# First chunk's query and key transposes, maxima and negation issued one token tile sooner in the last projection chunk of a routed-experts attention stage

## The edit

In the last projection chunk TensorE transposes chunk 0's queries and keys before token tile 0 and not after it, makes the first two maxima's scores after tile 1, and those of the last two after tile 2 and so before tile 3. ScalarE copies them out after its products of tile 0, and VectorE splits them before tile 1, takes the first two maxima before tile 2, and the last two with the negation before tile 3. `maximum_rows` and the transposes of chunk 1 stay behind tile 3.

```diff
@@ TensorE
                 pe.wait_ge(sem("lg_copied", s), after(C0 + CHUNKS - 1))
+                prep(0, 0)
                 project(CHUNKS - 1, 1, 0)
-                prep(0, 0)
                 project(CHUNKS - 1, 1, 1)
-                project(CHUNKS - 1, 1, 2)
                 maximum(0, 0)
                 maximum(0, 1)
-                project(CHUNKS - 1, 1, 3)
+                project(CHUNKS - 1, 1, 2)
                 maximum(0, 2)
                 maximum(0, 3)
+                project(CHUNKS - 1, 1, 3)
                 negated(0, 0)
                 prep(1, 0)
@@ ScalarE
-                        if not ahead and t == 1:
+                        if not ahead and t == 0:
                             prep(0, 0)
@@ VectorE
                 combine(CHUNKS - 1, 1, 0)
+                prep(0, 0)
                 combine(CHUNKS - 1, 1, 1)
-                prep(0, 0)
-                combine(CHUNKS - 1, 1, 2)
                 maximum(0, 0)
                 maximum(0, 1)
-                combine(CHUNKS - 1, 1, 3)
+                combine(CHUNKS - 1, 1, 2)
                 maximum(0, 2)
                 maximum(0, 3)
                 negated(0, 0)
+                combine(CHUNKS - 1, 1, 3)
                 maximum_rows(0, 0)
                 prep(1, 0)
```

## The program it belongs to

```
rw = softmax over the experts that a gate keeps                        # [tokens, 16]
q = einsum('bte,bted->btd', rw, einsum('btc,ecd->bted', h, q_proj))    # 64 wide; k and v alike
scores = einsum('bqd,bkd->bqk', q, k) / sqrt(64), causal
attn = softmax(scores) @ v
out = einsum('bted,edc->btc', attn[:, :, None, :] * rw[..., None], o_proj)
x = x + 0.5 * out
...
```

## Baseline

| | |
|---|---|
| median of 3 runs | 1110.51 us (1109.79 to 1111.07) |
| the profiled execution's own time | 1111.58 us |
| span of its trace | 1109.7 us |
| TensorE matmul busy | 941.4 us, 85% |
| VectorE busy | 758.0 us, 68% |
| ScalarE busy | 490.5 us, 44% |
| GpSimd busy | 336.9 us, 30% |
| mean granted TensorE clock | 0.924 |
| the chain that ended last | PE 72%, DVE 13%, issue 7%, ACT 5% |

### One profiled run, no edit

One profiled execution on the slowest core, in us unless ns is written; L12 is line 12 of the kernel. 1 busy time (PEld: TensorE's weight loads), 2 busy tenths in 40 slices (PEclk: granted clock), 3 DMA queues, 4 the chain that ended last, 5 costly groups with the idle time before them and its releaser, 6 DMA issues.

```text
span 1109.7 us, 15297 instructions
## 1 busy us (share of the span) xinstructions
PE 941.4 (85%) x5062; PEld 743.9 (67%) x5062; DVE 758.0 (68%) x2113; ACT 490.5 (44%) x1060; POOL 336.9 (30%) x358
## 2 busy tenths in 40 slices
PE   2738764737889999999999996979999989999997
PEld 1526532525679999866667665769999966667665
DVE  5576749576868998866467615768989866637633
ACT  2426573426534555543434334625555543343331
POOL 1525550325556666500000001226666510000000
PEclk9968876868979999989999997989999989999999
DMA  6000000000000000042123220000000023223221
GB/s 213 1 0 1 1 1 1 1 0 1 0 1 1 1 1 1 1 128 83 69 88 97 76 68 10 1 1 1 1 1 1 1 79 107 78 77 133 88 84 51
DMA packets 27438, 43.06 MB, mean 39 GB/s; under 512 B 5088, under 2 KB 9184, under 8 KB 27104
## 3 DMA queue, kind: packets, MB, share of 16 engines
q1 hardware_dynamic: 27360, 42.09, 11.9%
HBM read 39.45 MB, written 2.62 MB: 38 GB/s over the span
## 4 chain that ended last, share of the span: by engine, by line
PE 72%; DVE 13%; issue 7%; ACT 5%; DMA 1%; POOL 1%; SPq 0%; DVEq 0%; ACTq 0%
PE PS L740 22%; PE PS L858 11%; PE PS L831 11%; PE PS L795 3%; PE PS L819 3%; PE PS L820 3%; PE PS L635 2%; PE PS L722 2%; PE PS L665 2%; PE PS L586 1%; DVE xn L1361 1%; PE PS L591 1%; PE PS L840 1%; PE PS L650 1%; DVE acc L1606 1%
## 5 line engine op out<-in xcount | busy, mean ns | idle before, releaser
L1132 ACT ACTIVATE prod<-PS,gate_s 128x192 f32<-128x192 f32 x384 | 140.5, 418 | 124.9 <-PE PS L740 120.4
L1606 DVE SCALAR_TENSOR_TENSOR acc<-PS,gate_s,acc 128x192 f32<-128x192 f32 x512 | 187.8, 405 | 7.2 <-PE PS L740 5.5
L740 PE MATMUL PS<-wqkv_h,xt_h 128*128 128x384 f32 x512 | 181.4, 354 | 2.0 <-ACT prod L1132 1.9
L740 PE MATMUL PS<-wqkv_h,xt_l 128*128 128x384 f32 x512 | 174.1, 340 | 0.0
L740 PE MATMUL PS<-wqkv_l,xt_h 128*128 128x384 f32 x512 | 174.0, 340 | 0.0
L1173 ACT ACTIVATE p_t<-PS 128x512 f32<-128x512 f32 (+3 forms) x160 | 83.7, 531 | 186.1 <-PE PS L822 116.3
L858 PEld LDWEIGHTS PS<-late,mx_s 128*128 128x128 f32 x1024 | 132.6, 196 | 36.0 <-issue 29.5
L858 PE MATMUL PS<-late,mx_s 128*128 128x128 f32 x1024 | 138.8, 282 | 7.7 <-DVE X L1682 6.4
L831 PE MATMUL PS<-p_t,qkv 128*65 128x512 f32 (+3 forms) x320 | 143.1, 533 | 0.0
L1642 DVE TENSOR_REDUCE row_max<-PS 128x1 f32<-128x512 f32 (+3 forms) x160 | 93.8, 608 | 58.2 <-PE PS L795 42.6
L740 PEld LDWEIGHTS PS<-wqkv_h,xt_h 128*128 128x128 f32 x512 | 97.3, 190 | 11.7 <-DVE acc L1606 3.7
(11 more groups left out here) (241 smaller groups left out, 1683.6 us busy)
## 6 DMA issues: line engine op xcount, KB each, us to landing
mx_s<-spread SPq DMA_DIRECT2D x256, 128.0 KB, 2.9
out_dram<-X SPq DMA_DIRECT2D x8, 256.0 KB, 2.3
raw<-wqkv_dram SPq DMA_DIRECT2D x1, 1536.0 KB, 6.8
late<-late_dram SPq DMA_DIRECT2D x1, 1024.5 KB, 8.8
early<-early_dram SPq DMA_DIRECT2D x1, 745.5 KB, 4.2
spread<-rw_t SPq DMA_DIRECT2D x16, 32.0 KB, 1.6
raw<-split_dram SPq DMA_DIRECT2D x1, 384.0 KB, 7.7
w_gx<-w_in_dram SPq DMA_DIRECT2D x8, 1.0 KB, 2.5
```

Source lines behind the costliest of these rows:

```text
L740: last = nc.tensor.matmul(bank(4 + g % RING)[:, 0:2 * QKV], x_part[:, par, tok], w_part[:, cols], start=(m == 0), stop=(m == 2))
L1132: nc.scalar.activation(prod[:, t % 2, 2 * m + h, :], bank(4 + g % RING)[:, h * QKV:(h + 1) * QKV], ACT.Copy, scale=gate_s[:, par, t, e:e + ...
L1606: last = v.scalar_tensor_tensor(acc[:, q, h, :], y, weight, acc[:, q, h, :], ALU.mult, ALU.add)
```

## On the chip

New time over old: 0.996, so close to no change.

The changed kernel takes 1105.51 us (median of 18 runs, 1102.58 to 1109.26) against 1110.83 us before (18 runs): a ratio of 0.996, 95% interval 0.9949 to 0.9971. The changed kernel's 18 times lie in two groups of nine, 1102.58 to 1104.59 us and 1106.44 to 1109.26 us, and the median falls in the gap between them; those of the kernel before run from 1108.67 to 1113.97 us.

What follows compares the result with a forecast made beforehand. The prediction took TensorE to bound the projection, with GpSimd's chain deciding the first scores. About 0.6 us net in each of two stages gave 1.2 us, so 1109.3 us, range 1106.8 to 1110.9.

Steps and rivals of the forecast that it cites:

- GpSimd's last add will decide the first scores: End of the projection: with maxima and negation off VectorE's chain, GpSimd's chain, ending 0.67 us sooner before the change, decides.
- The last two maxima push tile 3 by about 0.65 us: Last projection tile: GpSimd's adds come about 0.65 us later, ending near 897.5; first scores start 0.0 to 0.2 us later.
- TensorE's 0.61 us stop behind ScalarE's copies moves and stays: In the projection, TensorE's 0.61 us wait for ScalarE's products moves from before tile 2 to before tile 1.
- The 0.78 us wait for ScalarE's last copy goes: Before the second chunk's maxima: earlier transposes let copies and splits end well ahead, removing a 0.78 us wait.
- the predicted net 0.6 us: Net gain expected in each of two stages, about 0.6 us, together 1.2 us or about 0.1%.
- The low clock stretch will remain: At the handovers the 1.2 GHz stretch was expected to remain, with idle TensorE near 2 us in one piece.
- a shorter one would give 2 to 4 us more: A low clock stretch shorter or absent in either stage would give 2 to 4 us more.
- one worse piece: Idle TensorE in one piece brings the low clock sooner or longer; with PSUM stalls about 1112.5 us; slower: chance 0.08.
- The rival that all of it is clock: From the experiments, at the handovers: most of the gain is clock, since less TensorE idles; no chance given.
- the rival that none is: From the experiments: the gain is the order of the work, and the clock differs by chance; no chance given.

Runs made afterwards that it cites:

- second profile of the kernel before: The kernel before, profiled once more with no edit: 1109.30 us.

## Looking back

### Why the prediction was wrong: the right wait, priced at the wrong clock

The main cause of the gain is that TensorE transposes the second chunk's queries and keys 1.9 us sooner, right behind the last projection tile and not behind a wait of 1.61 us for the negated maxima. ScalarE's four copies and VectorE's split, and with them the second chunk's first maximum, follow 1.9 us sooner too. Holding that one transposition back by 1.4 us in the changed kernel took it from 1105.25 to 1110.16 us, where the kernel before has 1111.06 us on the same chip. Moments below are measured from the end of GpSimd's add for the last tile of the chunk ahead of the last projection chunk, in each experts stage; a sum adds stage 3's and stage 5's moment of the third chunk's spread rows (its negated maxima as VectorE writes them for the scores), behind which every profile takes the same time to the stage's last spread product within 0.2 us.

- **"GpSimd's last add will decide the first scores, since the maxima leave VectorE's chain."** Right. TensorE's wait before the first scores is now 1.91 to 1.95 us and they start 0.1 us behind the end of GpSimd's add.
- **"The last two maxima push tile 3 by about 0.65 us, so the scores start where they did, or 0.2 us later."** Nearly right. GpSimd's add ends 0.35 us later, and the scores start 0.2 us sooner (18.9 against 19.1 us). The step missed that the transposes moved ahead of tile 0 are hidden: tile 1 begins 0.36 us sooner, because TensorE had stops in tile 0 before, the largest in stage 3 from 448.86 to 449.26, where its matmuls otherwise start every 0.18 us.
- **"TensorE's 0.61 us stop behind ScalarE's copies moves and stays."** Right, it is 0.76 and 0.77 us. It costs nothing new of weight.
- **"The 0.78 us wait for ScalarE's last copy goes, and that is its worth."** The wait went, but this is the term that was mis-sized. The row read 0.78 us because TensorE was at half clock and filled 2.2 us with work that takes 1.25 us at full clock (the first scores and the transposed gates). The second profile of the kernel before has both cases: 0.78 us in stage 3 at 1.2 GHz, 1.73 us in stage 5 at 2.4 GHz, and the maximum 2.99 and 2.98 us behind the first score in the two. The copies and the split fixed the maximum at 22.1 us whatever TensorE's clock, 3.8 us behind the transposes at 18.3. The transposes now start at 16.3 to 16.4, and where the clock is high the maximum starts at 20.2 us, again 3.8 us behind them: 1.9 us a stage, not the predicted net 0.6 us. So the copies do not end well ahead of TensorE's need, as the prediction had it; they still decide. Only where the clock fell does TensorE come later itself, at 20.8 and 20.4 us. From the maximum to the third chunk's spread rows it is 28.7 to 28.8 us in either order wherever the clock is 1.00, so all of the 1.9 us comes through. With the idle stretches of both orders filled by unused matmuls, and the clock at 1.00, the sums are 101.7 and 97.9 us: 3.9 us for the two stages from order alone.
- **"The low clock stretch will remain; a shorter one would give 2 to 4 us more."** The likelier case was wrong, and the outcome was named only as a possibility. Before, the clock fell at all four handovers of two profiles, for 6.8, 10.2, 6.8 and 3.4 us by the trace's record of the clock; after, it fell at two of four, for 3.4 us each. The price comes from the kernels with their idle stretches filled: the order of before with the clock so held up is 2.2 us shorter (103.9, the mean of 104.7 and 103.1, against 101.7), the changed order 0.9 us (98.7 against 97.9). So 1.3 us of the gain is clock at the handovers, less than the 2 to 4 us. The idle TensorE does not come in one worse piece, as the prediction feared: 1.9 us and then no more, where it was 1.6 us and then 0.8 to 1.7 us.

The sum by parts: 3.9 us of order and 1.3 us of clock are 5.2 us, and the measured gain is 5.3 us in the first comparison and 5.8 us in the second. The prediction had 1.2 us. That the sum meets the medians so closely is in part luck: what the profiles spend outside the two handovers, in code that was not touched, runs from 1001.6 to 1007.0 us, and the changed kernel's 18 times fall into two groups, around 1103 and 1108 us, with the median in the gap. By the times the split is less clear: with the idle stretches filled the two orders differ by 3.0 us, and the fillers gave 3.8 us to the kernel before and 1.0 us to the changed one, so 2.8 us of 5.8 us would be clock, a part of it behind the handovers. The rival that all of it is clock falls, since with the clock held up in both orders 3.9 us are left by the parts and 3.0 us by the times; the rival that none is falls too, since filling the idle stretches made the kernel before 3.8 us faster with nothing moved to an earlier place.

The Trainium skill ("TensorE: Matmul & The Clock Gate", section "A second HAM failure mode: psum-queue depth-cycling") tells of a kernel in which frequent small idle stretches between groups of matmuls make the clock go back and forth. The traces agree in that no long idle stretch was needed: none at the handover was longer than 2 us, and the clock fell to 0.50 about 1 us behind a stretch of 1.61 us in three of the kernel before's four handovers, and behind 1.61 and 1.73 us in the fourth. That many small ones do it, as in that kernel, no run here shows.

What stays open is a surplus in one pair of kernels. With unused matmuls in the idle stretches of both, the kernel with held-back transposes is 2.9 us longer at the two handovers and 5.1 and 6.3 us slower in two comparisons. In both pairs of profiles 1.2 us of the surplus sits at the end of the last stage, where the low stretch is 6.8 and not 3.4 us long; no run isolates the rest. Without the unused matmuls there is no such surplus: holding the transposes back cost 4.9 us by the times and 5.3 us by the handovers. The spread of the changed kernel's own times has one visible source in code that was not touched: from stage 3's end to stage 5's first tile it took 75.5 us in one profile and 78.4 us in another, where the clock was low for 13.7 and not 10.2 us just ahead of that tile. That the longer low stretch is the whole cause is not shown.

### What to carry to other kernels

A wait behind TensorE's work is read at the clock of that stretch: the same wait was 0.78 us at 1.2 GHz and 1.73 us at 2.4 GHz here. Measure instead the length of the chain that ends in the waited-for event (here 3.8 us from the transposes to the maximum, in either order) and ask how much sooner it can start, and when TensorE would be there at full clock; the smaller of the two is the most that an earlier start can give. When two chains meet at a handover, look one step on: here the second chunk's maxima, not the first scores, took the gain.

### What was not expected of the hardware

- Unused matmuls in idle stretches made a kernel faster: 1107.30 against 1111.06 us, with 16 more matmuls at each handover. Part of that lay behind the handovers: the end of the last stage took 8.5 us and not 9.9 to 10.1 us.
- The granted clock fell with no idle stretch of TensorE above 2 us (behind a single one of 1.61 us in the kernel before), and in the changed order one stretch of 1.91 us brought it down in one profile and not in another, in the same stage.
- The same untouched code at the end of the last stage took 8.5, 10.0 to 10.1 or 11.2 to 11.3 us in kernels that differ only at the handovers far ahead of it. The low stretch around its start was absent in the first case, 3.4 us in the second and 6.8 us in the third. It does not go by the place of the transposes: held back, they had 8.5 us without unused matmuls and 11.2 to 11.3 us with them.
